# Linear attention in a decoder layer: the reading of the key-value sums is turned round, from sums by feature to sums by token

### What is the reference?

```python
q = feature_map(split(x @ Wq.T + bq), orf)          # exp(...) + eps, 64 features a head
k = feature_map(split(x @ Wk.T + bk), orf)
v = split(x @ Wv.T + bv)
kv = jnp.einsum('nlm,nld->nmd', k, v)               # 64 x 16 a head
ksum = jnp.sum(k, axis=1)
buf = jnp.concatenate([kv, ksum[..., None]], axis=-1)
out = jnp.einsum('nlm,nmd->nld', q, buf)            # the reading, 17 columns a head
out = out[..., :-1] / out[..., -1:]
out = out.reshape(B, H, L, dh).transpose(0, 2, 1, 3).reshape(B, L, D)
return out @ Wo.T + bo
```

### What does the change do?

The operands of the reading change places. The query features of a pair (128 features x 112 tokens) are the weights, and the pair's block of `bd` (now 34 columns, without padding) is streamed; the sums have tokens as rows, all 16 heads side by side in 272 columns of `pa[1]`. The copy to `ao` on ScalarE and the four transposes on TensorE go, with their semaphores, and VectorE reads the sums from `pa[1]` as they are.

```diff
-        bd = sb("bd", [128, PAIRS, 64])
-        ao = sb("ao", [128, 4, T])
+        bd = sb("bd", [128, PAIRS, 2 * V1])
...
                 for j in range(PAIRS):
-                    r, c = 64 * (j % 2), j // 2
-                    mm = nc.tensor.matmul(pa[1][r:r + 64, c * T:(c + 1) * T], bd[:, j], qf[:, j % 2, j // 2],
+                    mm = nc.tensor.matmul(pa[1][0:T, j * 2 * V1:(j + 1) * 2 * V1], qf[:, j % 2, j // 2], bd[:, j],
                                           start=True, stop=True)
                 mm.then_inc(ao_mm.sem, 1)
 
-            def a_normalize(b, p):
+            def a_turn(b, p):
                 if b == 0:
                     pe.wait_ge(consts_in, 16)
-                pe.wait_ge(ao_ready.sem, ao_ready.at(b))
-                for c in range(4):
-                    mm = nc.tensor.transpose(pa[0][0:T, c * 128:c * 128 + 128], ao[:, c], idn)
-                mm.then_inc(aot_mm.sem, 1)
-
-            def a_turn(b, p):
                 pe.wait_ge(an_ready.sem, an_ready.at(b))
...
-            def a_read(b, p):
-                act.wait_ge(ao_mm.sem, ao_mm.at(b))
-                act.wait_ge(aot_mm.sem, aot_mm.back(b))
-                nc.scalar.copy(ao[:].rearrange("p c t -> p (c t)"), pa[1][:, 0:4 * T]).then_inc(ao_ready.sem, 1)
-
...
             def a_normalize(b, p):
-                dve.wait_ge(aot_mm.sem, aot_mm.at(b))
-                sums = pa[0][0:T, 0:512].rearrange("p (j r) -> p j r", j=PAIRS)[:, :, 0:2 * V1].rearrange(
-                    "p j (h d) -> p j h d", h=2)
+                dve.wait_ge(ao_mm.sem, ao_mm.at(b))
+                sums = pa[1][0:T, 0:H * V1].rearrange("p (j h d) -> p j h d", j=PAIRS, h=2)
```

More of the change, by code:

```diff
@@ L276, in build @@
         kv_mm, bd_ready = count("kv_mm"), count("bd_ready", 2)
-        ao_mm, ao_ready = count("ao_mm"), count("ao_ready")
-        aot_mm, rda_ready, an_ready = count("aot_mm"), count("rda_ready"), count("an_ready")
+        ao_mm = count("ao_mm")
+        rda_ready, an_ready = count("rda_ready"), count("an_ready")
         ant_mm, ant_ready = count("ant_mm"), count("ant_ready")
@@ L607, in _ @@
                 ("A", "qk"): a_qk, ("A", "v"): a_v, ("A", "k_features"): a_k_features, ("A", "q_features"): a_q_features,
-                ("A", "kv"): a_kv, ("A", "read"): a_read, ("A", "normalize"): a_normalize, ("A", "turn"): a_turn,
+                ("A", "kv"): a_kv, ("A", "read"): a_read, ("A", "turn"): a_turn,
                 ("A", "output"): a_output, ("A", "pack"): a_pack,
@@ L760, in _ @@
                 ("A", "qk"): a_qk, ("A", "high"): a_high, ("A", "k_features"): a_k_features,
-                ("A", "q_features"): a_q_features, ("A", "kv"): a_kv, ("A", "read"): a_read, ("A", "turn"): a_turn,
+                ("A", "q_features"): a_q_features, ("A", "kv"): a_kv, ("A", "turn"): a_turn,
                 ("A", "pack"): a_pack, ("B", "shift"): b_shift, ("B", "gather"): b_gather, ("T", "turn"): b_turn, ("T", "turn_x"): b_turn_x,
```

### Where does the old version spend its time?

One profiled execution on the slowest core, in us unless ns is written; L12 is line 12 of the kernel. 1 busy time (PEld: TensorE's weight loads), 2 busy tenths in 40 slices (PEclk: granted clock), 3 DMA queues, 4 the chain that ended last, 5 costly groups with the idle time before them and its releaser, 6 DMA issues.

```text
span 336.1 us, 10388 instructions
## 1 busy us (share of the span) xinstructions
PE 303.3 (90%) x4080; PEld 260.7 (78%) x4080; DVE 241.4 (72%) x621; ACT 184.7 (55%) x411; POOL 101.2 (30%) x173
## 2 busy tenths in 40 slices
PE   5463876899999999999999999999999999999992
PEld 4341644667988899889987999799979988899991
DVE  5526675498857877777878686867787799577863
ACT  2352547874775664655663675466556552573340
POOL 7222051214222322252224321523043233133331
PEclk9695698999999999999999999999999999999997
DMA  7688042740123021402140123002100210000000
GB/s 258 232 235 280 14 127 76 224 128 2 31 68 104 2 54 33 125 2 52 38 125 2 32 54 99 33 8 66 57 11 4 53 34 2 2 2 18 2 16 14
DMA packets 14210, 22.84 MB, mean 68 GB/s; under 512 B 2321, under 2 KB 10577, under 8 KB 14161
## 3 DMA queue, kind: packets, MB, share of 16 engines
q1 hardware_dynamic: 13138, 21.27, 21.3%
q10 hardware_dynamic: 1024, 0.92, 0.9%
HBM read 16.60 MB, written 0.92 MB: 52 GB/s over the span
## 4 chain that ended last, share of the span: by engine, by line
PE 81%; DVE 8%; issue 4%; ACT 3%; POOL 2%; DMA 1%; POOLq 0%; ACTq 0%; SPq 0%; DVEq 0%
PE pu L582 21%; PE pd L600 12%; PE ps L519 6%; PE ppv L507 6%; PE ps L487 5%; PE pa L390 5%; PE pa L410 4%; PE pa L417 3%; DVE mx L849 3%; PE pa L462 3%; PE pa L428 3%; PE pa L439 2%; PE ppv L546 2%; PE ps L496 2%; PE pa L399 2%
## 5 line engine op out<-in xcount | busy, mean ns | idle before, releaser
L849 DVE TENSOR_REDUCE mx<-ps 112x1 f32<-112x375 f32 x128 | 65.4, 540 | 16.2 <-PE ps L487 16.0
L1049 POOL TENSOR_TENSOR hd_l<-hd,hd_h 128x224 f16<-128x224 f32 x64 | 40.0, 629 | 108.6 <-ACT hd_h L738 104.8
L582 PE MATMUL pu<-x2h,wex_l 128*128 128x112 f16 x512 | 67.1, 213 | 0.4 <-DVE hd L955 0.4
L582 PE MATMUL pu<-x2h,wex_h 128*128 128x112 f16 x512 | 67.0, 213 | 0.0
L582 PE MATMUL pu<-x2l,wex_h 128*128 128x112 f16 x512 | 67.0, 213 | 0.0
L695 ACT ACTIVATE pr<-ps 125x448 f32<-125x448 f32 x96 | 48.6, 543 | 19.0 <-PE ps L519 16.0
L582 PEld LDWEIGHTS pu<-x2h,wex_l 128*128 128x128 f16 x512 | 41.4, 98 | 4.3 <-issue 1.6
L935 DVE SCALAR_TENSOR_TENSOR acc<-pd,gate,acc 112x256 f32<-112x256 f32 x56 | 26.9, 481 | 21.4 <-PE pd L600 21.1
L727 ACT ACTIVATE th<-pu 128x224 f32<-128x224 f32 x64 | 22.9, 357 | 33.6 <-PE pu L582 32.6
L487 PE MATMUL ps<-kp,qp 128*112 128x375 f16 x128 | 37.8, 342 | 2.7 <-ACT qp L679 1.2
L582 PEld LDWEIGHTS pu<-x2h,wex_h 128*128 128x128 f16 x512 | 37.6, 98 | 0.0
(11 more groups left out here) (124 smaller groups left out, 585.2 us busy)
## 6 DMA issues: line engine op xcount, KB each, us to landing
wex<-in_w_experts SPq DMA_DIRECT2D x8, 768.0 KB, 5.5
vx<-in_ctx_rows SPq DMA_DIRECT2D x8, 408.0 KB, 3.2
kc<-in_ctx_cols SPq DMA_DIRECT2D x8, 375.0 KB, 4.3
kp<-kc_h SPq DMA_DIRECT2D x64, 46.9 KB, 2.0
x_both_in<-in_x_both SPq DMA_DIRECT2D x8, 240.0 KB, 3.6
kp<-kc_l SPq DMA_DIRECT2D x32, 46.9 KB, 2.4
out<-yo ACTq DMA_DIRECT2D x8, 112.0 KB, 1.9
tail_in<-in_w_tail SPq DMA_DIRECT2D x1, 776.0 KB, 7.2
```

Of the source, the lines that this page charges most:

```text
L582: mm = nc.tensor.matmul(pu[e % 2][:, m * T:(m + 1) * T], ws[:, e, c:c + 128], xs[:, p, k], start=(n == 0), stop=(n == 3 * KT - 1))
L849: nc.vector.tensor_reduce(mx[:, h:h + 1], psc[h % 2][0:T, 0:S2], AX_X, ALU.max).then_inc(max_ready.sem, 1)
L1049: nc.gpsimd.tensor_tensor(hd_l[:, e % NH], hd[:, e % 2], hd_h[:, e % NH], ALU.subtract).then_inc(hd_low.sem, 1)
```

### What were the times without the change?

| | |
|---|---|
| time, median of 3 runs | 339.49 us (335.36 to 341.07) |
| the profiled execution: time, span | 337.9 us, 336.1 us |
| TensorE matmul (PE) busy | 303.3 us, 90% |
| TensorE weight load (PEld) busy | 260.7 us, 78% |
| VectorE (DVE), ScalarE (ACT), GpSimd (POOL) busy | 241.4, 184.7, 101.2 us |
| chain that ended last, by engine | PE 81%, DVE 8%, issue 4%, ACT 3% |
| mean granted clock of TensorE | 0.959 |

### What was expected?

It took TensorE, busy 303 of 336 us, to bound the stage. About -2.4 us against +1.6 us gave -1 us on 339.5: 338.5 us, with 334.5 to 342.5 eight times in ten.

### Did it help?

New time over old: 1.010, so slower.

The changed kernel took 341.24 us (median, 340.14 to 343.4) beside 337.86 us of the kernel before (335.36 to 341.07): a ratio of 1.010, 95% interval 1.0077 to 1.0122. That is 3.4 us slower, within the bound of 2% and against the direction of the forecast.

The account below looks back on a forecast made before the run.

Parts of the forecast that it names:

- 1.6 us of added work on TensorE: All eight batches: reading 0.63 us longer, transposes 0.43 us less, about +0.2 us a batch, +1.6 us in all.
- What TensorE does per batch: Reading on TensorE: 112-column weight loads set the pace at 0.097 us a pair, 1.55 us instead of 0.92 us.
- The transposes as 0.43 us of gain in every batch: TensorE, each batch: four transposes of 128 columns at 0.84 ns a column leave, 0.43 us less.
- The gain off the steady work: Batch 0's shorter path, TensorE's waits and ScalarE's shorter waits, together about -2.4 us.
- 0.6 us in batch 0: Batch 0, copy to reciprocal: 1.33 us removed, net 0.7 us after longer reading, 0.6 us beyond the booked transposes.
- 0.7 us for TensorE's wait for the copy: TensorE's waits for the copy, all in batch 0, go: 0.7 us.
- half of its 1.6 us of wait for the normalized values: TensorE's 1.6 us of waits for normalized values: half expected to go, as VectorE can begin earlier.
- 0.1 us in each batch for shorter waits of ScalarE: ScalarE loses 0.53 us of work a batch, mostly off the path; 0.1 us a batch credited for shorter waits.

### Why was the prediction wrong?

It forecast 338.5 us, 1 us faster: 1.6 us of added work on TensorE, 0.2 us in each of the eight batches, against 2.4 us gained because the copy and the transposes leave. The change made the kernel 3.4 us slower in one comparison (341.24 against 337.86 us) and 2.9 us in another (341.76 against 338.82 us). The step that failed is the gain of 2.4 us: only 0.6 us of it came, in batch 0, and no more of it shows in the time. With that, the sum would have stood at 1.6 - 0.6 = 1.0 us slower; a lower granted clock of TensorE, which was in no term of it, came on top.

Over all runs the changed kernel took 2.5 us more (341.31 against 338.80 us on average), and two causes of about the same size make that up. The first is TensorE's own work from batch 2 on, 0.9 to 1.1 us. The stretch from the reading of batch 2 to the end took 257.0 us in each of the four profiles in which these batches read in the old form, and 257.9 to 258.1 us in four of the five with the new one; in the fifth, where the clock fell in it, it took 259.5 us. With the new reading in batches 2 to 7 alone the kernel took 340.41 us against 338.77 us. The second is the clock: the runs' mean was 0.947 instead of 0.957. One line fitted through 142 runs of all the kernels gives 1.45 us for 0.01 of mean clock, so that is about 1.4 us, and at equal clock the change costs 1.1 us (+- 0.2, with runs taken as independent). That the clock costs time is shown by moving it; why it is lower in the changed kernel is not shown.

**What TensorE does per batch: right.** The prediction put the reading at 1.55 us; from batch 2 on it takes 1.51 us instead of 0.92 us. Weights of 112 columns go at 0.094 us for one load with its matmul (a record pair); before, two groups of 64 columns side by side went at 0.058 us. With 64 columns streamed instead of 34 the reading took 1.53 us, so the stream is hidden, and what is left to set the pace is the load. The Trainium skill ("TensorE: Matmul & The Clock Gate", section LDWEIGHTS) puts a weight load at its columns divided by 1.2, in ns, an estimate of 93 ns for 112; this case's 94 ns for a record pair agrees. The Trainium skill ("TensorEngine Tiling (Array Packing)", section When to Use Tiling) advises to swap operands so that a streamed side of at most 64 becomes the weights and the array is tiled by columns; the change went the other way, and the two rates agree with the advice.

**The transposes as 0.43 us of gain in every batch: too simple.** With it the prediction booked 0.2 us of loss in each batch, 1.2 us for the last six; the six together measured 1.1 us, but in other places, so the right total is partly luck. The transposes take 0.44 us in the chain of batch 2 and about 0.5 us in batch 4, but what that is worth depends on which engine is waited for there. The time from one batch's reading to the next one's grew by 0.08 us for each of the batches 4 to 6, where TensorE sets the pace and the longer reading and the missing transposes nearly cancel. From batch 2 to batch 3 it grew by 0.60 us (34.47 to 35.07), the whole of the longer reading; in three other profiles with the new reading it grew by about 0.45 us. The chain that ended last in batch 2, first before, then after, shows why:

```profile
79.06 0.92 PE pa L439 x16
79.98 0.30 PE ps L487
80.27 0.59 PE pu L582 x12
80.86 0.42 PE ps L487 x2
81.28 0.59 PE pu L582 x12
81.87 0.16 PE ps L487
82.03 0.44 PE pa L448 x4
```

```profile
80.48 1.51 PE pa L437 x16
81.99 0.18 PE ps L479
82.17 0.59 PE pu L574 x12
82.76 0.18 PE ps L479
...
82.96 1.00 DVE mx L835 x2
...
84.43 0.26 DVE rda L795
```

Before, the transposes (L448) stood beside VectorE's row maxima; now the chain goes through those maxima (L835), which start later because the reading ahead of them is longer, and the normalization (L795) waits behind them. The slot that the transposes left is a wait.

**The gain off the steady work, 2.4 us: only batch 0's part came.** Its terms were 0.6 us in batch 0, 0.7 us for TensorE's wait for the copy, half of its 1.6 us of wait for the normalized values, and 0.1 us in each batch for shorter waits of ScalarE; as written they add to 2.9 us, not 2.4. The 0.6 us doesn't follow from its rows either: 1.33 us removed less 0.43 us booked for the transposes leaves 0.9 us. In batch 0 the copy and the transposes were alone on the path, and 2.35 us from reading to reciprocal became 1.77 us. With the new reading in batch 0 alone, the runs at equal clock, by the fitted line, were 0.6 us (+- 0.2) faster. But TensorE's 0.7 us of wait for the copy is a piece of that same path in batch 0 and was counted twice. The shorter waits for the normalized values were given back at the next wait. TensorE's waits (us in total, times, longest), before and then after:

```profile
PE pa L462 <- ACT ant L671: 2.0, 2, 1.5
PE pa L454 <- DVE an L812: 1.6, 2, 0.8
```

```profile
PE pa L454 <- ACT ant L658: 2.9, 2, 2.4
...
PE pa L446 <- DVE an L798: 0.9, 1, 0.9
```

0.7 us less for the values, 0.9 us more for the copy of their transposes (`ant`). This doesn't hang on the clock: the wait for `ant` is 2.9 us in all four profiles without added matmuls whose batch 1 reads by token, and 2.0 us in all three whose batch 1 doesn't. The 0.1 us a batch for ScalarE isn't to be seen: the last six batches cost what the work on TensorE alone was booked at. In batch 1 that copy is behind other work of ScalarE in both kernels: the row copies from the maxima, then the splitting of an expert's weights. These are the chain's rows there, before and then after (`ps` x8 are eight transposes of the row maxima):

```profile
50.47 0.99 PE pa L439 x16
...
51.50 0.57 PE ps L496 x8
52.06 0.02 issue
52.09 0.42 ACT qp L685
```

```profile
49.15 2.05 PE pa L437 x16
51.20 0.85 PE ps L488 x8
52.05 0.02 issue
52.08 0.77 ACT qp L672
```

The copy and the transposes that went aren't on this chain at all, and the reading is. It began 1.32 us earlier after the change, and ScalarE's row copies (`qp`) began at the same moment: 1.06 us went into the reading and 0.28 us into the eight transposes behind it, both partly at half clock. Of the 1.32 us, 0.79 us were there before batch 0's reading, TensorE's first step that the change alters (it began at 20.12 instead of 20.91 us), so they are a difference of the executions and not a gain. In a second profile of the changed kernel batch 1's reading ran at full clock and took 1.76 us.

**The clock: not in the sum at all.** It turned a loss of about 1.1 us into one of 2.5 us. In the profile before, TensorE's clock was at half from about 55.8 to 59.2 us; in the one after, from within the reading of batch 1 (about 50.5 us) until 64.1 us, over work that then takes nearly twice as long: a row of 32 matmuls of the cross attention took 0.89 us at 61.83 us before and 1.63 us at 62.52 us after. With 86 small matmuls put into TensorE's waits of the first two batches the kernel before took 335.18 us against 338.77 us, at a mean clock of 0.980: the clock there is worth that much. With the new reading in batch 1 alone the kernel was 1.3 us slower, at equal clock only 0.1 us (+- 0.2). So what batch 1 costs comes with the clock. A batch-0 gain of 0.6 us was lost in the same way (339.22 against 338.82 us, mean clock 0.952). The lower clock is a matter of how often, not of every execution: with batches 0 and 1 left as before, one profile had the clock at half from 50 us on and reached batch 2's reading at 82.26 us, later than the changed kernel's 80.48 us.

**What stays open.** Why the mean granted clock is lower in the kernels that read by token in batch 0, in batch 1 or throughout isn't settled. Streaming 64 columns instead of 34 raised the mean clock from 0.946 to 0.954 and left the time within the spread (340.42 and 341.76 us, with overlapping intervals). The same matmuls in the waits of the changed kernel didn't hold its clock (0.972, 337.31 us) as they held that of the kernel before (0.980, 335.18 us), so the pair at equal, full clock wasn't had, and the equal-clock numbers rest on the fitted line. It is not exact: at equal clock the kernel that streams 64 columns is 0.5 us slower than the one that streams 34, though the readings differ by 0.02 us.

### What carries over to other kernels?

Price a matmul by its weight load as well as by its stream: turning operands round so that fewer columns stream gains nothing once the load sets the pace, and here it lost, because the old form ran two narrow groups side by side (0.058 against 0.094 us). Removed work is worth its time only where its engine is the one waited for; look it up in the chain of each stage, the first batches apart, and don't add a wait to the path that contains it. Where TensorE waits a lot, as in a pipeline's filling, put the granted clock into the sum as a range: with batch 1 alone changed the kernel lost 1.3 us, of which 0.1 us at equal clock. And take the clock from many runs, not from one pair of profiles.

### What did the runs show that had not been expected?

The same kernel ran at mean clocks from 0.940 to 0.970 (before) and from 0.937 to 0.954 (after), and the times go with it, 1.45 us for 0.01. The Trainium skill ("TensorE: Matmul & The Clock Gate", section What's actually happening) says that the chip looks at TensorE's activity in windows that aren't aligned with the kernel's start; the runs of one program falling into several groups of clock and time are in line with that. The clock can also fall while the profile shows TensorE busy throughout: in the changed kernel with the added matmuls it was 0.57 from 78 to 82 us after 3.96 us busy out of 4, right behind a reading with 0.094 us a pair and 34 streamed columns. The matmuls' own rows don't show such a fall coming; the column with the granted clock does.
